# Graph layer on one core: edge tile first in halves of 7 and 7, residual additions on VectorE, the last job in its own PSUM banks, a reordered front

### Which function is being tuned?

```python
xn = _layernorm(x)
# graph part: a weighted sum over the edges, both ways
w = alpha[edge_type, 0]
support = xn @ gnn_weight
out  = segment_sum(w[:, None] * support[dst], src, N)
out += segment_sum(w[:, None] * support[src], dst, N)
gnn = out + gnn_bias
# mix part: linear attention, 8 heads of 32, then a layernorm with gamma
q, k, v = split(xn @ Wqkv, 3)
q = softmax(q, axis=channels) * SCALE
k = softmax(k, axis=nodes)
mix = layernorm_gamma((q @ (k.T @ v)) @ Wout, gamma)
x = x + gnn + mix
# expert part: a shared MLP, and the best 2 of 4 experts
z = _layernorm(x)
gates = softmax(z @ gW + gb); topv, topi = top_k(gates, 2)
return x + shared_mlp(z) + sum(softmax(topv) * experts(z)[topi])
```

### What does the change do?

Each group's additions run in the order edge tile, tile 0, tile 1, ... for the first group of a body, and with the edge tile last for the second; a slot that the next body overwrites is read in the first step instead of the eighth. The halves of a body become 7 and 7 tiles (8 and 6 before). The residual additions (x, bias, attention part, and the job's residual) leave TensorE and ScalarE and are made by VectorE. The last job uses banks of its own and starts 9 steps, not 17, behind the one before, as far as its sums allow. The 39 checks of neighbouring edges move to earlier steps. In the front, two chunks of x and one weight are loaded behind the stores of the lists, these stores are fewer, ScalarE copies two halves per bank instead of one tile at a time, and TensorE takes the edge types in another order.

```diff
-    HA, HB = 8, 6
-    QUARTS = [0, 13, 25, 37, NB]
+    QUARTS = [0, 16, 32, 44, NB]
-    SAME_AT = {12 * k: k for k in range(1, HALO)}
+    SAME_AT = {EXP0 - 2 + (5 * k) // 3: k for k in range(1, HALO)}
+    def summed(b):
+        return STEPS * b + (7 if b < BODIES - 1 else LT)
...
-        at = max(at, STEPS * ((needed(n) - 1) // 2 + 1) + 7)
+        at = max(at, summed((needed(n) - 1) // 2) + 8)
         MLP_AT.append(at)
-        at += EVERY
+        at += EVERY if n < PAIRS - 2 else 9
+    LASTJOB = PAIRS - 1
+    VERDICT = MLP_AT[-2] + 16
...
+        def banks(job):
+            return (1, 6, 4, 3, 0) if isinstance(job, int) and job == LASTJOB else (2, 3, 4, 5, 7)
...
# SyncE: the front, and the rows that a job loads
-            for c in range(CHUNKS):
+            def load_x(c):
...
+            for c in range(3):
+                load_x(c)
...
+            for c in range(3, CHUNKS):
+                load_x(c)
+            sp.dma_start(wqkv_s[:], wqkv.rearrange("(k p) n -> p k n", p=P)).then_inc(s_wq, 16)
...
             def load_rows(n, job):
                 sp.wait_ge(f_y, job)
-                sp.dma_start(x_in[0:U], pair_rows(x, n)).then_inc(f_bl, 16)
                 sp.dma_start(base_in[0:U], pair_rows(base_dram, n)).then_inc(f_bl, 16)
...
# GpSimd: the lists, then the gathers
-            pool.wait_ge(e_st[0], 16 * (2 * COPIES + 3))
+            pool.wait_ge(e_st, 16 * (4 * COPIES - 1))
             for b in range(NB):
-                if b == NB // 2:
-                    pool.wait_ge(e_st[1], 32 * COPIES)
...
                     if b >= 2 and i == 0:
                         pool.wait_ge(g_mm, STEPS * (b - 2) + 4)
-                    if b >= 2 and i == HA:
+                    if b >= 2 and i == GT:
                         pool.wait_ge(g_mm, STEPS * (b - 2) + 8)
-                    if b >= 2 and i == BT - 1:
-                        pool.wait_ge(g_mm, STEPS * (b - 1) + 8)
+                    if b >= 2 and i == BT - 2:
+                        pool.wait_ge(g_mm, STEPS * (b - 1) + 1)
...
# ScalarE
-                    for j in range(tiles):
-                        last = act.copy(o[:, j], v[:, j])
+                for h in range(2):
+                    last = act.copy(w[:, :, :, 1 - h], v[:, :, :, h])
...
-            def scale_base(n):
-                    last = act.activation(base_o[0:U, s], o_n[0:U, s], ACT.Copy, scale=rstd[0:U, s:s + 1])
...
-            def copy_res(job, par):
-                act.copy(res[0:U, par], bank[3][0:U].rearrange("p (s d) -> p s d", s=2)).then_inc(f_rc, 1)
...
-            def copy_out(job, stored):
-                act.copy(res_o[0:U], bank[2][0:U].rearrange("p (s d) -> p s d", s=2)).then_inc(f_res, 1)
...
# VectorE
-                c0, n_ = (0, HA) if hf == 0 else (HA, HB)
+                c0, n_ = GT * hf, GT
...
                 if job is not None:
+                    dve.wait_ge(f_y, job + 1)
+                    dve.wait_ge(f_bl, 16 * (job + 1))
+                    dve.wait_ge(f_zn, job)
+                    V.tensor_tensor(res[0:U, par], bank[banks(job)[1]][0:U].rearrange("p (s d) -> p s d", s=2),
+                                    base_in[0:U], ALU.add).then_inc(f_rc, 1)
...
+                    dve.wait_ge(q_ln, 2 * n + 2)
+                    dve.wait_ge(q_x, 16 * (n + 1))
...
+                    for s in range(2):
+                        t.mark(V.scalar_tensor_tensor(base_o[0:U, s], o_n[0:U, s], rstd[0:U, s:s + 1], x_in[0:U, s],
+                                                      ALU.mult, ALU.add))
+                    t.settle()
+                    V.tensor_tensor(base_o[0:U], base_o[0:U], gnnb_b[0:U].unsqueeze(1).to_broadcast([U, 2, D]),
+                                    ALU.add).then_inc(q_base, 1)
...
+            def result(job, par, stored):
+                dve.wait_ge(f_o, job + 1)
...
+                V.tensor_tensor(res_o[0:U], bank[banks(job)[0]][0:U].rearrange("p (s d) -> p s d", s=2), res[0:U, par],
+                                ALU.add).then_inc(f_res, 1)
...
-                if step == TOTAL + 6:
+                if step == VERDICT:
                     verdict()
...
# TensorE
-            for r in range(R):
+            order = (0, 7, 1, 2, 8, 3, 9, 4, 5, 10, 6)
+            for n, r in enumerate(order):
...
+                    edge = s == (STEPS - 1 if h else 0)
+                    if b == 0 and h == 0 and edge:
+                        continue
+                    slot = (BT * par + BT - 1 if h else BT * (1 - par) + BT - 2) if edge else BT * par + 2 * s - 1 + h
+                    i = 2 * (s % 4) + h if not last_body else (LT if edge else s - 1)
...
                 for s in range(2):
-                    to = bank[3][0:U, s * D:s * D + D]
-                    M(to, ones[0:1, 0:U], gnnb_l[:], start=True, stop=False)
-                    M(to, ident[0:U, 0:U], x_in[0:U, s], start=False, stop=False)
-                    M(to, ident[0:U, 0:U], base_in[0:U, s], start=False, stop=False)
                     for k in range(K2):
...
-                    M(to, ident[0:U, 0:U], res[0:U, par, s], start=True, stop=False)
-                    M(to, h2t[:, c], sw3_s, start=False, stop=False)
+                    M(to, h2t[:, c], sw3_s, start=True, stop=False)
```

More of the change, by code:

```diff
@@ L325, in program @@
             "edge_one_hot", "edge_part", "alpha_diagonal", "edge_weight_sum", "edge_weight", "edge_key", "list_key"))
-        e_st = [sem(f"list_stored{h}") for h in range(2)]
+        e_st = sem("list_stored")
         i_pick, i_start, i_index, i_lst = (sem(n) for n in (
@@ L396, in _ @@
                 sp.dma_start(bass.AP(tensor=list_dram.tensor, offset=2 * (j + 1) * LROWS * SLOTS - rest,
-                                     ap=[[rest, 1], [1, rest]]), iota_c[0:1, 0:rest]).then_inc(e_st[0], 16)
+                                     ap=[[rest, 1], [1, rest]]), iota_c[0:1, 0:rest]).then_inc(e_st, 16)
             sp.wait_ge(e_w, 2)
             sp.wait_ge(e_lkey, 1)
[L400 to L411, removed]
+            for j in range(COPIES):
+                for p0, p1 in ((0, 112), (112, NG)):
+                    at_ = (j * LROWS * SLOTS - j * SHIFT + p0 * GE) * 2
+                    if p0 == 0 and j:
+                        skip = j * SHIFT
+                        sp.dma_start(bass.AP(tensor=list_dram.tensor, offset=at_ + 2 * skip,
+                                             ap=[[2 * GE, 1], [1, 2 * (GE - skip)]]),
+                                     list_s[0:1, skip:GE]).then_inc(e_st, 16)
+                        p0, p1, at_ = 1, 113, at_ + 2 * GE
+                    elif j:
+                        p0, at_ = 113, at_ + 2 * GE
+                    sp.dma_start(bass.AP(tensor=list_dram.tensor, offset=at_, ap=[[2 * GE, p1 - p0], [1, 2 * GE]]),
+                                 list_s[p0:p1]).then_inc(e_st, 16)
+            for c in range(3, CHUNKS):
+                load_x(c)
+            sp.dma_start(wqkv_s[:], wqkv.rearrange("(k p) n -> p k n", p=P)).then_inc(s_wq, 16)
             def store_xn(c):
@@ L485, in beside @@
             def beside(step):
[L486 to L489, removed]
+                if step in STORE_AT:
+                    store_sum(STORE_AT[step])
                 for n, o in due(step + 2, P2_AT, 0):
@@ L532, in _ @@
                 sp.wait_ge(f_st, 32 * PAIRS)
+            sp.wait_ge(f_st, 16 * PAIRS)
         @block.gpsimd
@@ L746, in copy_agg @@
                 act.wait_ge(f_at, job + 1)
-                act.copy(agg_t, bank[2][:, 0:2 * U2].rearrange("p (k n) -> p k n", k=K2)).then_inc(f_atc, 1)
-            def scale_base(n):
[L750 to L753, removed]
-                    last = act.activation(base_o[0:U, s], o_n[0:U, s], ACT.Copy, scale=rstd[0:U, s:s + 1])
-                last.then_inc(q_base, 1)
-            def copy_res(job, par):
-                act.wait_ge(f_y, job + 1)
-                if not (isinstance(job, int) and job < 2):
-                    act.wait_ge(f_o, job - 1)
-                act.copy(res[0:U, par], bank[3][0:U].rearrange("p (s d) -> p s d", s=2)).then_inc(f_rc, 1)
+                act.copy(agg_t, bank[banks(job)[0]][:, 0:2 * U2].rearrange("p (k n) -> p k n", k=K2)).then_inc(f_atc, 1)
             def normalize(job, par):
@@ L773, in copy_z @@
                 act.wait_ge(f_eb, job)
-                act.copy(z_t, bank[2][:, 0:2 * U2].rearrange("p (k n) -> p k n", k=K2)).then_inc(f_ztc, 1)
+                act.copy(z_t, bank[banks(job)[0]][:, 0:2 * U2].rearrange("p (k n) -> p k n", k=K2)).then_inc(f_ztc, 1)
             def relu1(job, half):
@@ L780, in relu1 @@
                     for p in range(K2):
-                        act.activation(h1t[:, p], bank[4][:, p * U2:p * U2 + U2], ACT.Relu, bias=sb1_s[:, p:p + 1])
+                        act.activation(h1t[:, p], bank[banks(job)[2]][:, p * U2:p * U2 + U2], ACT.Relu, bias=sb1_s[:, p:p + 1])
                 act.wait_ge((f_ea, f_eb)[half], job + 1)
                 for e in (2 * half, 2 * half + 1):
```

(112 more changed lines are left out.)

125 lines of the change are left out of this document (59 added, 66 removed).

### What does the profiler show before the change?

How to read it: one execution, slowest core, us unless ns; L and a number is a source line. 1 busy time by engine, 2 the same in 40 slices (tenths; PEclk the granted TensorE clock), 3 DMA queues, 4 the chain that set the end, 5 groups by cost and what they waited for, 6 DMA issues and landing times.

```text
span 1503.3 us, 17902 instructions
## 1 busy us (share of the span) xinstructions
PE 1211.7 (81%) x5452; PEld 752.7 (50%) x5452; DVE 857.4 (57%) x2702; ACT 453.4 (30%) x1652; POOL 878.2 (58%) x900
## 2 busy tenths in 40 slices
PE   5258888746888988789788889888898888988777
PEld 2233455424455655456455556454555555645454
DVE  7725534665775565575567655566646665456420
ACT  6722521112333132232323322323222332232221
POOL 4576566776676565765667655566556665556100
PEclk9589899777989887898789897878977889787977
DMA  9585466665565554545545544555455555554210
GB/s 199 172 233 155 143 187 196 180 174 155 138 173 143 149 154 137 157 134 147 167 133 163 167 139 141 150 151 153 143 151 159 149 146 139 142 148 137 67 33 15
DMA packets 128133, 222.45 MB, mean 148 GB/s; under 512 B 26089, under 2 KB 86275, under 8 KB 128036
## 3 DMA queue, kind: packets, MB, share of 16 engines
q0 software_dynamic: 54752, 152.23, 37.1%
q1 hardware_dynamic: 73140, 69.05, 15.9%
q10 hardware_dynamic: 144, 0.01, 0.0%
HBM read 188.39 MB, written 32.82 MB: 147 GB/s over the span
## 4 chain that ended last, share of the span: by engine, by line
PE 54%; DVE 15%; POOL 10%; DMA 9%; issue 6%; ACT 3%; SPq 2%; DVEq 0%; POOLq 0%; ACTq 0%
PE bank L1443 11%; POOL gath L593 7%; PE bank L1561 6%; PE bank L1553 5%; DMA gath<-table,cols 4%; PE bank L1598 4%; POOL gath L572 3%; PE bank L1390 3%; DMA xn_in<-table 3%; PE bank L1544 3%; PE bank L1508 2%; PE bank L1585 2%; PE bank L1531 2%; PE bank L1596 2%; PE bank L1594 2%
## 5 line engine op out<-in xcount | busy, mean ns | idle before, releaser
L593 POOL DMA_INDIRECT gath<-table,cols x831 | 815.3, 981 | 473.6 <-issue 237.9
L1443 PE MATMUL bank<-gath,hot 128*64 128x256 f32 x1898 | 332.8, 460 | 165.2 <-DVE hot L1090 165.2
L1443 PEld LDWEIGHTS bank<-gath,hot 128*64 128x64 f32 x1898 | 125.8, 156 | 301.6 <-DVE hot L1090 184.3
L1071 DVE TENSOR_TENSOR match<-gath,rkey 128x384 f32<-128x384 f32 (+1 forms) x119 | 60.2, 506 | 308.7 <-DMA gath<-table,cols 308.3
L734 ACT ACTIVATE region<-bank,head 125x32 f32<-125x32 f32 x400 | 107.4, 287 | 153.3 <-DVE head L1155 153.3
L1561 PE MATMUL bank<-region 128*128 128x250 f32 x400 | 105.1, 411 | 0.0
L1075 DVE TENSOR_REDUCE found<-match 128x16 f32<-128x768 f32 (+1 forms) x119 | 101.3, 851 | 4.1
L1561 PEld LDWEIGHTS bank<-region 128*128 128x128 f32 x400 | 87.4, 219 | 14.5 <-issue 0.4
L1088 DVE TENSOR_TENSOR hot<-iota_w,rel 128x512 f32<-128x512 f32 (+1 forms) x120 | 82.7, 689 | 4.2 <-DVE wall L1082 0.2
L1090 DVE TENSOR_TENSOR hot<-hot,wall 128x512 f32<-128x512 f32 (+1 forms) x120 | 82.3, 686 | 4.1
L1390 PE MATMUL bank<-ident,region 125*128 125x125 f32 x400 | 75.1, 323 | 10.1 <-ACT region L767 3.8
(11 more groups left out here) (248 smaller groups left out, 1892.1 us busy)
## 6 DMA issues: line engine op xcount, KB each, us to landing
gath<-table,cols POOLq DMA_INDIRECT x831, 3.4
agg_dram<-s_out SPq DMA_DIRECT2D x119, 64.0 KB
xn_in<-table SPq DMA_DIRECT2D x25, 250.0 KB
base_dram<-region SPq DMA_DIRECT2D x25, 250.0 KB
region<-agg_dram SPq DMA_DIRECT2D x25, 250.0 KB
region<-in_x_dram SPq DMA_DIRECT2D x25, 250.0 KB
region<-base_dram SPq DMA_DIRECT2D x25, 250.0 KB
out_dram<-region SPq DMA_DIRECT2D x25, 250.0 KB
```

The source lines that it names most:

```text
L593: pool.indirect_dma_start(gath[:, BT * par + i], None, table[0:N, :], bass.IndirectOffsetOnAxis(ap=cols[:, b, i:i + 1], axis=0)).then_inc( ...
L1443: last = M(bank[par][WINDOW * h:WINDOW * h + WINDOW, 0:D], hot[:, k % 4, i], gath[:, slot, 0:D], start=(s == 0), stop=edge or (b == 0 and ...
```

### How long did it take before?

| what | value |
| --- | --- |
| median of 3 runs | 1505.72 us |
| the profiled execution, its own time | 1505.3 us |
| its span in the trace | 1503.3 us |
| granted TensorE clock, mean | 0.835 |
| TensorE matmul busy | 1211.7 us (81%) |
| VectorE busy | 857.4 us (57%) |
| GpSimd busy | 878.2 us (58%) |
| first step of TensorE's sums / last gather issued | about 133 us / about 1397 us |
| one VectorE addition of 128x500 with an operand in PSUM (line 1206) | 674 ns |
| one VectorE check of 119x896 (line 1051), 39 in all | 1090 ns |
| chain that ended last | PE 54%, DVE 15%, POOL 10%, DMA 9%, issue 6% |

### Did it help?

Faster: a run takes 7.5% less time than it did.

Four executions of the changed kernel took 1387.62 to 1400.72 us, with a median of 1394.53 us; four executions of the kernel before have a median of 1506.71 us. The ratio is 0.9248 (95% interval 0.9197 to 0.9298): faster by about 112 us. The time lies inside the range that was given, 50 us above the point.

The account below looks back on a forecast made before the run. It took a loop of latencies beside a nearly full TensorE as the bound, with GpSimd then setting a floor. 1505.7 less 135 (stretch), 20 (tail) and 5 (front) gave 1345 us, range 1295 to 1415.

Parts of the forecast that it names:

- 135 us less in the stretch of the bodies: Between 360 and 1400 us, where the change acts most: 905 us instead of 1040.
- 5 in the front: Start of the kernel: the change gains perhaps 5 us there.
- The loop: Between 360 and 1400 us: TensorE waits for one-hot matrices, these for gathers, these for slots TensorE has not read.
- GpSimd's own wait for TensorE: Whole kernel: 229.3 us in 49 waits should nearly go, since a body's last slot is free seven steps earlier.
- TensorE's work: Removed matmuls: 134.4 us of records count as about 100 us of TensorE's time, some 90 between 360 and 1400 us.
- the 905 us for that stretch: Between 360 and 1400 us: GpSimd's floor of about 843 us, raised to 905 for VectorE's in-order waits for TensorE and ScalarE.
- The tail's 20 us: Last 73.3 us, two jobs taking turns in the same banks: with its own banks the last overlaps, about 20 us less.
- The slower case: VectorE's additions, ahead of the one-hot matrices, delay TensorE by all 70 us: about 1555 us; slower given 0.03.

### Why was the prediction right in its direction, and 50 us too low?

The prediction was 1345 us: 135 us less in the stretch of the bodies, 20 in the tail, 5 in the front. Measured: 1394.5 us, 112 us faster than before.

**The main cause of the gain is two parts of the change that need each other:** the additions that left TensorE, and the slot of the ring that is free after the first step of a body instead of the eighth. With both undone, and all the rest of the change kept, the kernel took 1516.6 us, a ratio of 1.0054 (1.0016 to 1.0092) to the kernel before. With the early slot alone put back in, 1462.4 us; with the additions alone on VectorE, 1476.4 us; with both, 1394.5 us. So alone they are worth 54 and 40 us, and together 122 (44, 33 and 121 by the ratios to the kernel before, measured beside each). The rest of the change (halves of 7 and 7, earlier checks, the last job's banks, the front) shows no gain beside the two undone; whether it gains beside the two in place was not tried.

**The loop was read rightly.** The prediction said that TensorE waits for one-hot matrices, these for gathers, and these for slots that TensorE has not read. With the last gather late again, as before, the kernel took 1479.7 us, 85 us more than the changed one. VectorE's wait for gathers was 308.3 us before, 28.0 us after, and 168.6 us with that one wait restored. GpSimd's own wait for TensorE, 229.3 us, was to go nearly all; 107.1 us stayed. And of the work taken from TensorE inside such a loop, more than half is given back as waiting here: with the slot freed only in the eighth step, moving the additions to VectorE took 97 to 112 us off TensorE's busy time and left 56 to 72 us more idle time (two runs).

**TensorE's work was sized too low.** The prediction counted 100 of the 134.4 us of the removed matmuls' records, because the records overlap, and 90 of them in the stretch between 360 and 1400 us. TensorE's busy time fell by 134.5 us in all and by 122.6 us in the stretch with as many gathers; with the additions alone put back on TensorE it rose by 120.4 us. This term missed to the other side.

**The step that failed is the 905 us for that stretch**, which took 945. With about 808 us of work left, the prediction let TensorE's idle time there fall from 142 to 97 us, since VectorE, busy 637 of 1040 us, had room; some 60 us were allowed for VectorE's in-order waits. It rose to 170 us. TensorE's work fell 33 us further than was counted, to 775 us, so two errors of opposite sign partly cancelled, and that the total came within 50 us is in part luck. Room on average is not room at the moment that counts: the moments of a job (means and variances for its layernorms), lengthened by the moved additions, stand in VectorE's program order ahead of a one-hot matrix, and VectorE gets to gathered rows that have landed only when they are done. The Trainium skill, "PSUM — Partial Sum Buffer", section "Engine vs sequencer instructions", calls the queues of ScalarE, VectorE and GpSimd strict FIFO; the trace agrees: VectorE ran in that order while TensorE waited 7.82 us for the matrix behind it. VectorE's share of the chain that ended last rose from 15 to 36%. With 2.4 us a job of scaling and adding moved four steps later, and not one instruction less, the kernel took 1364.1 us, 30 us faster, and TensorE's wait for one-hot matrices fell from 180.0 to 144.2 us. In the stretch that gave 24 of the 40 us that it was missed by (921 us), and idle time of 123 us against the 97 that were predicted; the rest stays open. The 30 us are what the place in the order is worth, and not the price of the moved additions alone: 0.87 of the 2.4 us, the scaling by gamma, stood there in the kernel before too. With all additions back on TensorE its wait was 138.8 us and not 180.0, but that run also gave TensorE 120 us more to do, and does not part the two.

**VectorE's largest wait may be part of the rest.** It waits 215 us for the output matmuls in the changed kernel, a wait that the moved last addition of a job created. TensorE works nearly all that time; but VectorE is late afterwards, and the chain that ended last runs through this addition in 17 of the 25 jobs. With it back on TensorE and ScalarE the kernel took 1411.1 us, 17 us more. That does not clear the wait: TensorE was busy 22.6 us longer, and VectorE waited 180.1 us for ScalarE instead, which waited for the same matmuls. What the wait costs is not shown.

**The tail's 20 us came to 3.** From the last gather to the end it took 105.6 us before and 102.7 us after. The banks of its own let the last job start, but TensorE's order still puts its graph matmuls behind the second layer of the job before: in the changed kernel's chain that layer ends at 1343.9 us and the last job's graph matmuls begin at 1343.9 us, 49 us ahead of the end; before, they began at 1452.3 us, 51 us ahead. This is read from the two chains and was not tried by a run.

**The slower case**, in which VectorE's additions delay TensorE by all their 70 us and only the tail gains, did not come; but its mechanism, additions in VectorE's order ahead of the one-hot matrices, is the one that the moved instructions showed.

### What carries over to other kernels?

When work moves from a full engine to one with room, look not at the receiving engine's busy share but at what stands behind the new instructions in its program order, and put them after the instruction that the full engine waits for: the same instructions four steps later were worth 30 us here. Two limits of one loop have to be lifted together: each alone gave 40 to 54 us, both 122 us. A wait that is taken off one engine can come back on it through another: here 215 us for TensorE became 180 us for ScalarE. Look for the wait in the new profile, and for whether the chain that ended last runs through it, before calling it harmless or gone.

### What did the runs show that was not expected?

The two gains were taken as a sum, and they are more than that: 122.1 us against 94.4 by the medians. And with GpSimd's wait for TensorE only halved (229.3 to 107.1 us), VectorE's wait for gathers nearly ended (308.3 to 28.0 us). With the last gather of a body waiting again as before, GpSimd waited 200.0 us and VectorE 168.6 us; with that gather free and the additions back on TensorE, GpSimd waited 172.2 us and VectorE only 43.2 us. It counts which gather waits, and not only for how long.
